# Four rows to a partition in the last phase, and a scatter that starts with its first pair

## The chip, the cores and the metric

The kernel runs on one NeuronCore of a Trainium2 chip. The metric is the device time of one execution in microseconds. A NeuronCore has five engines with an instruction stream each: TensorE (PE) multiplies matrices into PSUM, VectorE (DVE), ScalarE (ACT) and GpSimd (POOL) work element by element, SyncE (SP) issues copies. Copies between DRAM and SBUF run on 16 DMA engines; SP, ACT and POOL put them into a queue each, and an instruction waits for another engine or a copy by a semaphore's count. Indirect copies, whose row numbers come from a tile, are issued by POOL here.

## The reference

One layer on 8 sequences of 2048 tokens with 256 features, 16,384 tokens in all, in float32.

```
x1  = layernorm(x + mamba(x))          # selective scan, 16 states, inner width 512
xn  = x1 / rms(x1) * norm_weight
logits = xn @ router_weight.T + router_bias;  probs = softmax(logits)
idx = top_k(logits.T, 1024)            # each of 16 experts takes the 1024 tokens with its highest logits
h   = gelu(xn[idx] @ fc1.T + b1)       # 256 -> 1024
y   = h @ fc2.T + b2                   # 1024 -> 256
out = zeros.at[idx].add(y * gates);  gate_sums = zeros.at[idx].add(gates)
out = out / gate_sums  where gate_sums > 0
result = layernorm(x1 + out)
```

A token can be taken by several experts or by none, so the experts' results are added into rows of x1.

## The kernel before

Three functions put three stages one behind the other, each in blocks of their own; at the end of a block all engines meet before the next one begins. The **Mamba phase** (`mamba_phase`) works through 32 chunks of 512 tokens and writes to DRAM the rows of x1, a table of normalised rows with their probabilities, and the router's logits. It loads each chunk of x twice: as `xT`, features on partitions, 4 KB in a row to a partition (L254), and as `xk`, tokens on partitions, in four rows of 1 KB (L258).

The **experts phase** (`experts_phase`) first finds, for each expert, the threshold of its 1024 tokens. Then it goes through the 16 experts with the five engines in a pipeline. DVE's `make_hots` compares slots with counters (a one-hot of 128 x 16384 values, L1409), PE's `make_list` (L1271) and `fold_list` turn it into a list of row numbers, `idx`, on 128 partitions by 8 columns. POOL gathers the rows of the table in eight indirect copies (`gather`, L1493) and one number for each row in eight more (`gather_inv`, L1502). PE transposes them (`turn`), and computes `fc1` (L1306) and `fc2` (L1318). The result of `fc2` comes in 8 blocks of 128 tokens, two to a pair, so four pairs (PAIRS) to an expert: for each pair DVE adds the bias (`add_bias`, L1460), ACT multiplies by the gate into the tile `give` (`times_gate`, L1377) and raises the semaphore `given` by one. POOL's `scatter` (L1512) then adds the 8 blocks to the rows of x1 in DRAM, with one indirect copy a block, each raising `added`.

The order on an engine is the order in which its program is written. POOL's is, for each expert e: `gather` and `gather_inv` of expert e + 1, then `scatter` of e. `scatter` waits until all copies of the scatter before have landed (two experts can add to the same row), then for all four pairs of its own expert. The last expert has no gather ahead of its scatter. After it POOL waits for all scatters to land:

```python
                experts(pool, body)
                pool.wait_ge(added, E * 16 * KT)
```

The **last phase** (`final_phase`) normalises the rows of x1 in 32 pieces of 512 rows, 512 KB each, with four buffers. SP loads a piece (L1575) as soon as ACT has finished with the buffer's last piece; DVE takes statistics of four groups (L1591, L1595, L1598), POOL the power -0.5 (L1625), DVE the shift (L1604), ACT applies scale and shift (L1638) and issues the store of the piece (L1642). In DVE's program the shift of a piece stands behind the statistics of the next:

```python
                    for r in range(R + 1):
                        if r < R:
                            combine(i, r)
                        if r:
                            shift_of(i, r - 1)
```

`rows_of` gives the DRAM side of loads and stores. Before the change a piece's row number is q * 128 + p for partition p and group q, so that a partition's four groups lie 128 rows apart, 1 KB each.

Of the kernel before, what the change touches and what calls it, by code (L numbers as in the profile page):

```python
# [7 lines left out]
P = 128  # L8
CH = 512
Q = CH // P  # L10
# [35 lines left out]
def wait(eng, sem, count):  # L46

    if isinstance(count, int):
        count = Count(None, 0, count)
    assert count.per == 0 or count.base >= 1  # L50
    if count.per or count.base > 0:
        eng.wait_ge(sem, count.value())  # L52
# [941 lines left out]
def experts_phase(nc, d):  # L994
# [20 lines left out]
    with ExitStack() as ctx:  # L1015
# [3 lines left out]
        def sem(name):  # L1019
            return ctx.enter_context(nc.semaphore(name))  # L1020
# [11 lines left out]
        with ExitStack() as ctx2:  # L1032
# [31 lines left out]
            with nc.Block() as block:  # L1064
                @block.sync
                def _(sp):
                    sp.dma_start(lg[:], d["logits"][:, CH:].rearrange("e (j t) -> e j t", j=J)).then_inc(tk_in, 16)
                    for dst, src in ((same, "same"), (before, "before"), (ident, "ident"), (ident_h, "ident_h")):
                        sp.dma_start(dst[:], d[src]).then_inc(tk_in, 16)
                    sp.dma_start(probs[:], d["table"][CH:, D:].rearrange("(b p) e -> p b e", p=P)).then_inc(probs_in, 16)  # L1070
# [140 lines left out]
        turned, turn_copied, fc1_made, gelu_made, fc2_made, bias_added, given, added, waited = (  # L1211
            sem("turned"), sem("turn_copied"), sem("fc1_made"), sem("gelu_made"), sem("fc2_made"),
            sem("bias_added"), sem("given"), sem("added"), sem("waited"))
        inv_ops, inv_turned, inv_copied, inv_stored, inv_gathered = (
            sem("inv_ops"), sem("inv_turned"), sem("inv_copied"), sem("inv_stored"), sem("inv_gathered"))
        PAIRS = -(-KT // 2)
# [8 lines left out]
        def experts(eng, body):  # L1225


            for par in range(2):
                body(Count(None, 0, par), par, False)
            with eng.Fori(0, E // 2 - 2) as i:  # L1230
                for par in range(2):
                    body(Count(i, 2, par + 2), par, False)
            for par in range(2):
                body(Count(None, 0, E - 2 + par), par, par == 1)

        NC2 = 6
        with nc.Block() as block:
# [246 lines left out]
            @block.gpsimd  # L1484
            def _(pool):
                def gather(e, par):
                    wait(pool, idx_ops, (e + 1) * 2)
                    if e.per or e.base > 1:
                        wait(pool, turned, (e + -1) * TURNS)
                        wait(pool, gates_made, (e + -1) * 1)  # L1490
                    pool.sem_inc(waited, 1)
                    for q in range(KT):
                        pool.indirect_dma_start(  # L1493
                            out=rows[:, par, q, :], out_offset=None, in_=d["table"],
                            in_offset=bass.IndirectOffsetOnAxis(ap=idx[:, par, q:q + 1], axis=0)).then_inc(gathered, 16)

                def gather_inv(e, par):
                    if e.per == 0 and e.base == 0:
                        pool.wait_ge(inv_stored, 32)
                        pool.sem_inc(waited, 1)  # L1500
                    for q in range(KT):
                        pool.indirect_dma_start(  # L1502
                            out=inv_own[:, par, q:q + 1], out_offset=None, in_=d["inv"],
                            in_offset=bass.IndirectOffsetOnAxis(ap=idx[:, par, q:q + 1], axis=0)).then_inc(inv_gathered, 16)

                def scatter(e, par):
                    if e.per or e.base:
                        wait(pool, added, e * (16 * KT))
                    wait(pool, given, (e + 1) * PAIRS)
                    pool.sem_inc(waited, 1)  # L1510
                    for q in range(KT):
                        pool.indirect_dma_start(  # L1512
                            out=d["x1"], out_offset=bass.IndirectOffsetOnAxis(ap=idx[:, par, q:q + 1], axis=0),
                            in_=give[:, par, q, :], in_offset=None,
                            compute_op=ALU.add).then_inc(added, 16)

                gather(Count(None, 0, 0), 0)
                gather_inv(Count(None, 0, 0), 0)

                def body(e, par, last):  # L1520
                    if not last:
                        gather(e + 1, 1 - par)
                        gather_inv(e + 1, 1 - par)
                    scatter(e, par)

                experts(pool, body)
                pool.wait_ge(added, E * 16 * KT)


def final_phase(nc, d):  # L1530
# [5 lines left out]
    with ExitStack() as ctx:  # L1536
# [29 lines left out]
            return Count(None, 0, 0) if i is None else Count(i, 1, 1)  # L1566

        def rows_of(t, c):
            return t.rearrange("(c q p) d -> c p q d", q=Q, p=P)[c.value()]

        with nc.Block() as block:
            @block.sync
            def _(sp):
                def load(c, r):
                    sp.dma_start(x1[:, r], rows_of(d["x1"], c + 1)).then_inc(loaded[r], 16)  # L1575

                for r in range(R):
                    load(Count(None, 0, r), r)

                with sp.Fori(0, NI - 1) as i:  # L1580
                    for r in range(R):
                        wait(sp, normed, Count(i, R, r + 1))
                        load(Count(i, R, R + r), r)
# [45 lines left out]
            @block.scalar  # L1629
            def _(act):  # L1630
                def body(i):
                    for r in range(R):
                        c = number(i, r)
                        wait(act, shifted, c + 1)
                        if i is not None:
                            wait(act, left[r], turn(i) * 16)
                        for q in range(Q):
                            op = act.activation(out[:, r, q, :], x1[:, r, q, :], ACT.Identity,  # L1638
                                                scale=rstd[:, r, q:q + 1], bias=shift[:, r, q:q + 1])
                        op.then_inc(normed, 1)  # L1640
                        wait(act, normed, c + 1)
                        act.dma_start(rows_of(d["out"], c), out[:, r]).then_inc(left[r], 16)  # L1642

                rounds(act, body)
                for r in range(R):
                    act.wait_ge(left[r], 16 * NI)
# [81 lines left out]
```

## Time and profile before

| | us |
|---|---|
| median of three runs | 5282.06 (5280.05 to 5289.94) |
| the profiled execution | 5277.26, its span 5275.5 |
| Mamba phase, from the span's start | about 3964 |
| thresholds and set-up of the first expert | about 3964 to 4200 |
| experts | about 4200 to 5162 |
| last phase | 5162.7 to 5275.5 |

The page's busy times, and its slices of the span (40, each 132 us; a digit is the busy share in tenths):

```profile
PE 4703.6 (89%) x22170; PEld 2920.5 (55%) x22170; DVE 3920.5 (74%) x4943; ACT 3440.9 (65%) x5547; POOL 3843.5 (73%) x1394
...
PE   6999999999999999999999999999981399999990
...
POOL 3787888888777888887888888888850167777753
PEclk8999999999999999999999999999995699999995
DMA  1111111112111111111111111111111133323328
```

PE is the matrix multiplications, PEld the loads of their stationary side, which lie beside them. PEclk is the granted clock in tenths; DMA is the mean busy share of the 16 DMA engines. The slices before the last eight are the Mamba phase and the thresholds, the next seven the experts, and the last slice is mostly the last phase. Queue names: q1 is SP's, q10 ACT's, q0 POOL's.

### The profile page before, as it was taken

The page shows a single profiled execution, that of the slowest core. Times are in us where ns is not written, and L with a number is a line of the kernel's source. Part 1 is how long each engine was busy: PE and PEld are TensorE (multiplying, and loading weights), DVE is VectorE, ACT ScalarE, POOL GpSimd, SP SyncE. Part 2 cuts the span into 40 slices and gives each one's busy share as a digit, 9 for nine tenths or more (in the row PEclk, how much of TensorE's full clock was granted, in tenths as well). Part 3 has the DMA queues.
Part 4 walks back from the last instruction along what each step waited for, and adds up shares of the span by engine and source line. Part 5 has one row for each costly group of instructions (what it writes and reads, how often), then busy time and mean ns, then how long its engine had stood idle before and what let it go on. Part 6 is the DMA issues. An engine that isn't in the chain of part 4 may idle for free. (4 is left out here: it accounts for less than half of the span.)

```text
span 5275.5 us, 73356 instructions
## 1 busy us (share of the span) xinstructions
PE 4703.6 (89%) x22170; PEld 2920.5 (55%) x22170; DVE 3920.5 (74%) x4943; ACT 3440.9 (65%) x5547; POOL 3843.5 (73%) x1394
## 2 busy tenths in 40 slices
PE   6999999999999999999999999999981399999990
PEld 3555555555555555555555555555551266666660
DVE  1898888889888888888888888888876633343324
ACT  3788788878778777887888777788860122232225
POOL 3787888888777888887888888888850167777753
PEclk8999999999999999999999999999995699999995
DMA  1111111112111111111111111111111133323328
GB/s 48 57 50 57 50 57 50 54 57 69 50 50 57 49 57 50 49 61 61 59 49 57 50 49 57 50 62 55 65 41 22 44 69 75 84 67 74 73 45 262
DMA packets 172965, 322.46 MB, mean 61 GB/s; under 512 B 36776, under 2 KB 142444, under 8 KB 151708
## 3 DMA queue, kind: packets, MB, share of 16 engines
q1 hardware_dynamic: 127004, 266.34, 15.5%
q0 software_dynamic: 28672, 34.69, 4.2%
q10 hardware_dynamic: 16896, 16.78, 0.9%
q8 instruction: 175, 2.87, 0.2%
q14 instruction: 218, 1.79, 0.1%
HBM read 246.28 MB, written 71.47 MB: 60 GB/s over the span
## 5 line engine op out<-in xcount | busy, mean ns | idle before, releaser
L932 POOL TENSOR_TENSOR sb_h<-sb_dtu,sb_b_row 128x2048 f32<-128x2048 f32 x512 | 2317.7, 4540 | 559.7 <-PE hT_ps L423 555.4
L805 DVE TENSOR_TENSOR_SCAN sb_h<-da_ps,sb_state,sb_h 128x512 f32<-128x512 f32 x1536 | 1909.0, 1272 | 117.5 <-ACT da_ps L638 98.5
L638 ACT ACTIVATE da_ps<-sb_dt,sb_a_neg 128x512 f32<-128x512 f32 x2050 | 1391.7, 688 | 180.7 <-DVE sb_h L805 160.0
L423 PEld LDWEIGHTS hT_ps<-sb_ident,sb_h 128*128 128x128 f32 x8208 | 991.1, 143 | 816.3 <-issue 472.3
L423 PE MATMUL hT_ps<-sb_ident,sb_h 128*128 128x128 f32 x8208 | 1195.5, 279 | 122.5 <-ACT sb_chT L648 95.9
L429 PE MATMUL sum_ps<-sb_chT,sb_ident 128*128 128x512 f32 x2052 | 1138.6, 641 | 8.6 <-ACT sb_chT L648 8.1
L648 ACT ACTIVATE sb_chT<-hT_ps,sb_cT 128x512 f32<-128x512 f32 x1026 | 702.5, 685 | 380.3 <-PE hT_ps L423 375.1
L821 DVE SCALAR_TENSOR_TENSOR sb_yT<-hT_ps,sb_cT,sb_yT 128x512 f32<-128x512 f32 x1026 | 752.9, 734 | 141.4 <-PE hT_ps L423 137.2
L805 DVE TENSOR_TENSOR_SCAN sb_h<-da_ps,sb_h 128x512 f32<-128x512 f32 x512 | 607.5, 1212 | 171.0 <-POOL sb_h L932 100.5
L360 PE MATMUL f_ps<-sb_u,sb_conv_d 128*128 128x512 f32 x1088 | 536.2, 593 | 0.0
L429 PEld LDWEIGHTS sum_ps<-sb_chT,sb_ident 128*128 128x128 f32 x2052 | 340.5, 200 | 333.4 <-ACT sb_chT L648 221.0
L1512 POOL DMA_INDIRECT rows_x<-sb_give,sb_idx x128 | 433.4, 3386 | 113.6 <-ACT sb_give L1377 74.3
L1318 PE MATMUL o_ps<-sb_w,sb_hT 128*128 128x256 f32 x2048 | 452.6, 381 | 0.0
L1306 PE MATMUL h_ps<-sb_xeT,sb_w 128*128 128x512 f32 x1024 | 442.4, 593 | 0.0
L1318 PEld LDWEIGHTS o_ps<-sb_w,sb_hT 128*128 128x128 f32 x2048 | 387.0, 191 | 51.5 <-issue 0.7
L1493 POOL DMA_INDIRECT sb_rows<-rows_table,sb_idx x128 | 125.2, 978 | 367.9 <-DVE sb_idx L1429 300.3
L1460 DVE TENSOR_TENSOR sb_yb<-o_ps,sb_b 128x512 f32<-128x512 f32 x64 | 44.3, 692 | 445.9 <-PE o_ps L1318 445.9
L1366 ACT ACTIVATE sb_hT<-h_ps,sb_b 128x512 f32<-128x512 f32 x256 | 184.5, 721 | 245.9 <-PE h_ps L1306 245.9
L1377 ACT ACTIVATE sb_give<-sb_yb,sb_gates 128x256 f32<-128x256 f32 x128 | 58.0, 500 | 432.6 <-DVE sb_yb L1460 432.6
L1306 PEld LDWEIGHTS h_ps<-sb_xeT,sb_w 128*128 128x128 f32 x1024 | 194.1, 191 | 236.9 <-issue 236.9
L1409 DVE TENSOR_TENSOR sb_hot_lo<-sb_slot_lo,sb_iota_lo 128x16384 bf16<-128x16384 bf16 x16 | 275.6, 17223 | 0.0
L352 PE MATMUL f_ps<-sb_xT,sb_w_in 128*128 128x512 f32 x544 | 260.0, 603 | 16.4 <-DVE sb_d_diag L877 16.4
(161 smaller groups left out, 5227.4 us busy)
## 6 DMA issues: line engine op xcount, KB each, us to landing
sb_b_row<-b_rows SPq DMA_DIRECT2D x130, 1024.0 KB, 4.8
sb_w<-in_W SPq DMA_DIRECT2D x32, 1024.0 KB, 6.4
rows_table<-sb_row SPq DMA_DIRECT2D x33, 544.0 KB
sb_xT<-in_xT SPq DMA_DIRECT2D x34, 512.0 KB, 4.2
sb_xk<-in_x SPq DMA_DIRECT2D x33, 512.0 KB, 4.1
rows_x<-sb_xk SPq DMA_DIRECT2D x33, 512.0 KB
sb_x_f<-rows_x SPq DMA_DIRECT2D x32, 512.0 KB, 5.2
out<-sb_out_f ACTq DMA_DIRECT2D x32, 512.0 KB, 5.7
```

Source lines behind the costliest of these rows:

```text
L360: mm = pe.matmul(front("conv", m), conv_d[:, m, k, :], u[:, m, k:k + CH], start=k == 0, stop=k == TAPS - 1, skip_group_check=True)
L423: t = pe.transpose(hT_ps[:, 0 if q in ON_ACT else 1, m * P:(m + 1) * P], h[:, slot, m, q * P:(q + 1) * P], ident[:])
L429: pe.matmul(sum_ps[:, q - 2, :], ident[:], chT[:, q - 2, :], start=False, stop=last, skip_group_check=True).then_inc(summed.sem, 1)
L638: act.activation(da_ps[:, m % 2, :], dt[:, slot, m, :], ACT.Exp, scale=a_neg[:, m, n:n + 1]).then_inc(decayed.sem, 1)
L648: act.activation(chT[:, q - 2, :], hT_ps[:, 0, :], ACT.Copy, scale=cT[:, slot, q, n:n + 1]).then_inc(scaled.sem, 1)
L805: dve.tensor_tensor_scan(h[:, n % 4, m, :], da_ps[:, m % 2, :], h[:, n % 4, m, :], before, ALU.mult, ALU.add).then_inc(scanned.sem, 1)
L821: dve.scalar_tensor_tensor(yT[:, slot, q, :], hT_ps[:, 1, :], cT[:, slot, q, n:n + 1], yT[:, slot, q, :], ALU.mult, ALU.add).then_inc(adde ...
L932: pool.tensor_tensor(h[:, n % 4], dtu[:, slot], b_row[:, n // GN % 2, n % GN, :].unsqueeze(1).to_broadcast([P, M, CH]), ALU.mult).then_inc ...
L1306: mm = pe.matmul(h_ps[:, n % 2, 0:HW], w1[:, par, k, f * P:(f + 1) * P], xeT[:, par, k, hf * HW:(hf + 1) * HW], start=k == 0, stop=k == KD ...
L1318: mm = pe.matmul(o_ps[:, n % 2, q % 2, :], hT[:, f, q * P:(q + 1) * P], w2[:, par, f, :], start=f == 0, stop=f == FT - 1)
L1409: dve.tensor_tensor(hot_lo[:], lo.unsqueeze(3).to_broadcast([P, NB, J, P]), iota_lo[:].unsqueeze(1).unsqueeze(1).to_broadcast([P, NB, J, P ...
L1512: pool.indirect_dma_start(out=d["x1"], out_offset=bass.IndirectOffsetOnAxis(ap=idx[:, par, q:q + 1], axis=0), in_=give[:, par, q, :], in_o ...
```

## The change

`scatter` waits for the pair that a block belongs to ahead of each second block, and no longer for all four pairs at its start. In the last phase `rows_of` gives each partition four rows that follow each other in DRAM, so that its load and its store are one piece of 4 KB for a partition. Load and store use the same `rows_of`, and each row is normalised by itself.

```diff
--- before.py
+++ after.py
@@ -1506,9 +1506,11 @@
                 def scatter(e, par):
                     if e.per or e.base:
                         wait(pool, added, e * (16 * KT))
-                    wait(pool, given, (e + 1) * PAIRS)
-                    pool.sem_inc(waited, 1)
+                        pool.sem_inc(waited, 1)
                     for q in range(KT):
+                        if q % 2 == 0:
+                            wait(pool, given, e * PAIRS + (q // 2 + 1))
+                            pool.sem_inc(waited, 1)
                         pool.indirect_dma_start(
                             out=d["x1"], out_offset=bass.IndirectOffsetOnAxis(ap=idx[:, par, q:q + 1], axis=0),
                             in_=give[:, par, q, :], in_offset=None,
@@ -1566,7 +1568,7 @@
             return Count(None, 0, 0) if i is None else Count(i, 1, 1)
 
         def rows_of(t, c):
-            return t.rearrange("(c q p) d -> c p q d", q=Q, p=P)[c.value()]
+            return t.rearrange("(c p q) d -> c p q d", q=Q, p=P)[c.value()]
 
         with nc.Block() as block:
             @block.sync
```

## Rows read from the trace of the kernel before

**Rows 1.** Busy times of two stretches: engine busy (x instructions), PEclk, DMA share, GB/s.
```profile
4300.00:4400.00 100.00, 100.00 (x590) 64.22 (x588) 42.64 (x19) 32.85 (x52) 78.76 (x39) 1.00 0.33 76
5200.00:5275.00 75.00, 0.00 (x0) 0.00 (x0) 42.69 (x209) 46.31 (x90) 21.14 (x21) 0.50 0.94 307
```

**Rows 2.** Timeline of the last expert's end: start us, us, engine, work [idle before].
```profile
5132.93 0.91 ACT L1377 ACTIVATE sb_give<-sb_yb,sb_gates 128x256 f32<-128x256 f32 x2 [6.00 <-DVE sb_yb L1460]
...
5139.84 0.91 ACT L1377 ACTIVATE sb_give<-sb_yb,sb_gates 128x256 f32<-128x256 f32 x2 [6.00 <-DVE sb_yb L1460]
...
5141.53 1.55 POOL L1512 DMA_INDIRECT rows_x<-sb_give,sb_idx  x1 [41.25 <-ACT sb_give L1377]
...
5154.56 1.56 POOL L1512 DMA_INDIRECT rows_x<-sb_give,sb_idx  x1 [0.30 <-issue]
```

**Rows 3.** Instructions of L1237, the experts' block end: duration ns, start us.
```profile
L1237 POOLq COMPARE_BRANCH  x1: 41/41/41, 5158.4 to 5158.4; - x1
...
L1237 POOLq DRAIN  x1: 3972/3972/3972, 5158.5 to 5158.5; - x1
```

**Rows 4.** The chain of waits in the last phase: start us, us, what.
```profile
5162.73 3.94 DMA sb_x_f<-rows_x
...
5246.00 5.25 DMA sb_x_f<-rows_x
...
5253.54 2.08 ACT sb_out_f L1638 x4
...
5256.40 2.08 ACT sb_out_f L1638 x4
...
5258.65 6.12 DMA sb_x_f<-rows_x
```

**Rows 5.** Timeline of ACT in the last phase.
```profile
5170.98 2.07 ACT L1638 ACTIVATE sb_out_f<-sb_x_f,sb_shift_f,sb_rstd_f 128x256 f32<-128x256 f32 x4 [30.24 <-DVE sb_shift_f L1604]
...
5198.62 2.07 ACT L1638 ACTIVATE sb_out_f<-sb_x_f,sb_shift_f,sb_rstd_f 128x256 f32<-128x256 f32 x4 [0.81 <-DVE sb_shift_f L1604]
...
5201.49 2.07 ACT L1638 ACTIVATE sb_out_f<-sb_x_f,sb_shift_f,sb_rstd_f 128x256 f32<-128x256 f32 x4 [0.79 <-DVE sb_shift_f L1604]
...
5269.83 2.07 ACT L1638 ACTIVATE sb_out_f<-sb_x_f,sb_shift_f,sb_rstd_f 128x256 f32<-128x256 f32 x4 [0.70 <-ACT sb_out_f L1638]
```

**Rows 6.** Timeline of POOL, DVE and PE in two of the middle experts.
```profile
4966.88 1.61 POOL L1512 DMA_INDIRECT rows_x<-sb_give,sb_idx  x1 [2.49 <-ACT sb_give L1377]
...
4966.90 17.23 DVE L1409 TENSOR_TENSOR sb_hot_lo<-sb_slot_lo,sb_iota_lo 128x16384 bf16<-128x16384 bf16 x1
...
5025.90 17.22 DVE L1409 TENSOR_TENSOR sb_hot_lo<-sb_slot_lo,sb_iota_lo 128x16384 bf16<-128x16384 bf16 x1
...
5026.27 18.35 POOL L1512 DMA_INDIRECT rows_x<-sb_give,sb_idx  x1 [2.54 <-ACT sb_give L1377]
...
5052.03 2.14 PE L1271 MATMUL quarter_ps<-sb_hot_lo,sb_where 128*16 128x128 bf16 x128
...
5063.25 1.02 POOL L1493 DMA_INDIRECT sb_rows<-rows_table,sb_idx  x1 [5.62 <-DVE sb_idx L1429]
```

**Rows 7.** DMA landings of L1575 (last phase), L254 (xT) and L258 (xk).
```profile
DMA to landing us min/median/max: 3.9/5.2/6.8
...
DMA to landing us min/median/max: 3.3/4.2/5.1
...
DMA to landing us min/median/max: 3.7/4.1/5.0
```

**Rows 8.** Busy times: load of xT, load of xk, last phase.
```profile
99.00:99.50 0.50, 0.50 (x6) 0.32 (x4) 0.00 (x0) 0.48 (x2) 0.50 (x1) 1.00 1.02 410
...
100.00:101.00 1.00, 0.54 (x2) 0.00 (x0) 0.00 (x0) 0.59 (x1) 1.00 (x1) 1.00 1.09 387
...
5201.00:5202.00 1.00, 0.00 (x0) 0.00 (x0) 0.37 (x4) 0.51 (x2) 0.61 (x1) 0.50 1.08 385
```

## The prediction

> **What bounds the kernel now.** I read the page's slices first: TensorE runs at nine tenths or more through the Mamba stage and again through the experts, and nothing of it is left in the last slices, where the DMA share climbs. Then the busy times by stretch: in a stretch of the experts TensorE is busy 100.00 of 100 us at the full clock, in the last 75 us it does nothing, no engine is much over half busy, and the DMA engines are at 0.94 [rows 1]. So inside the experts only TensorE's work counts, and the change adds none there. What can move is the seam between experts and last phase, and the last phase itself.
>
> The seam: ACT writes the last pair of blocks of the last expert from 5139.84 to 5140.75, and only then does POOL begin that expert's eight scatters, at 5141.53; the last is issued at 5154.56 [rows 2]. POOL sees all of it landed and branches at 5158.4, then sits in a DRAIN of 3.97 us to 5162.5 [rows 3], and SP issues the first load of the last phase at 5162.73 [rows 4]. Every other engine has been idle since 5140.75.
>
> The last phase: 32 pieces, each loaded (512 KB), normalised by DVE, POOL and ACT, and stored (512 KB). In the chain of waits one round from load to load takes 5258.65 - 5246.00 = 12.65 us, of which the load is 5.25 and the rest 7.40 [rows 4]. A round is four pieces: DVE takes the shift of a piece only after the statistics of the next, so the chain goes load of piece c+1, DVE, ACT on c, ACT on c+1, load of c+5. ACT's first and last starts are 98.85 us apart [rows 5], 3.19 us for each of 31 steps; where nothing holds it back, ACT needs 2.87 (5198.62 to 5201.49). The last phase is therefore bound by the round, and the round by how long a load takes.
>
> **The change, part by part.**
>
> *The scatter in pairs.* In the last expert ACT's pairs come 6.91 us apart (5132.93, 5139.84), the eight scatters 1.86 us apart (5141.53 to 5154.56, seven steps) [rows 2]. Two scatters, 3.7 us, go into the 6.9 between pairs, so POOL has issued six when the fourth pair comes, at 5140.75. It then issues two in place of eight: the last begins at 5143.39 in place of 5154.56, 11.17 us earlier. Landing, branch, DRAIN and first load follow as before. What of this could differ is the DRAIN, whose length no row explains: from gone (3.97 us more) to long enough to eat the gain (-11.2). I take it as unchanged, since no step between issue and branch changes.
>
> The three added waits and increments of an expert cost POOL at most the 0.78 us that the present one takes from ACT's end to the first issue. In the last expert only the one before the fourth pair counts, and it stands where the old one stood. In the other experts the pairs have long been written, but the last, when POOL comes from the gathers; its scatter can begin up to the 2.54 us sooner that POOL idles there [rows 6]. Behind it on POOL stand the gathers for the expert after the next, and POOL waits 5.62 us for their indices anyway. Cost there: nothing, as TensorE hides it; if that cover went, 4 x 0.78 us for each of 15 experts, 47 us at the very most.
>
> *Pieces of 4 KB.* The bytes, instructions and arithmetic are the same; a 512 KB copy becomes 128 pieces in place of 512. The issue costs nothing new. The trace has both kinds of piece: x's transposed chunk comes in 4 KB pieces, the plain chunk in 1 KB ones, and their medians from issue to landing are 4.2 and 4.1 us, with little else running [rows 7]. So the fixed part of a load does not care, and the smallest landing in the last phase, 3.9, is near it; its median there is 5.2, because stores and other loads share the engines. What can shrink is that share. In rate, half a microsecond of 4 KB pieces shows 410 GB/s, a microsecond of 1 KB pieces 387, and a microsecond of loads and stores mixed in the last phase 385 [rows 8]: 1 KB pieces have a ceiling at 387, and 4 KB pieces go at least 6% above it.
>
> The Trainium skill speaks against expecting much here: "DMA: Bandwidth & Descriptors", section "Why small descriptors are slow (HBM only)", puts the loss at about three bus cycles a packet and holds joining packets worth it only at 256 B or less. By its beats, 4 x (32 + 3) against 128 + 3, the estimate is 7% more rate for 4 KB, and the trace's 410 over 387 agrees with that; by its advice the sum would lose its second term.
>
> The two bounds: if the DMA engines were the only limit, 33.55 MB would take 86.7 us at 387 and 81.8 at 410, a gain of 4.9. If only the round counts, a load shares the engines with one store, 1.049 MB, 2.71 us at 387 and 2.56 at 410, a gain of 0.15 in each of 31/4 rounds, 1.2 in all. The share of 0.94 says that both hold in part, so I take 3. Further out: a loss, if 4 KB pieces hold up each other (priced among the rivals), and a gain of 9.9 us at the most, when ACT becomes the bound: 31 x 2.87 = 89.0 in place of 98.85.
>
> *Sum*: 11.2 + 3 = 14.2 us less. On the profiled execution (5275.5 of span, 5277.26 in all) that is 5263.1; the median of the three runs is 5282.06, 4.8 above it, and 14.2 below that is 5267.9. I forecast 5268.
>
> **The rivals.**
>
> *Piece size does not matter.* For it: the full microseconds of the last phase already show 385, and lone loads land alike. Against it: the 410. Then only the scatter counts: 5282.1 - 11.2 = 5271.
>
> *ACT becomes the bound.* The load in the chain has to fall from 5.25 to 11.48 - 7.40 = 4.1 us. For it: 4 KB loads landed in 4.2 [rows 7]. Against it: those had the engines to themselves. Then 11.2 + 9.9 = 21.1 less, 5261. A loss by the larger pieces would be of such a size too, with the other sign: a load slower by 0.5 us a round costs 3.9, 5275.
>
> *The seam does not follow the scatter.* If the DRAIN ends when it ended before, only the 3 us are left: 5279. For it: 3.97 us with no work beside them. Against it: it starts right behind the branch.
>
> *The slower one: the earlier scatter gets in DVE's way.* In the middle experts DVE's one-hot (17.22 us) holds up whichever scatter is issued beside it: the one at 5026.27 took 18.35 us in place of 1.56 [rows 6]. The Trainium skill, "SBUF — State Buffer", section "Who interferes with whom", says of the port pair that the two engines share that it is an exclusive lock, held by whichever starts first for its whole instruction; the scatter now starts first. As the rows have it: the one-hot ends at 5043.12 and TensorE takes it up at 5052.03, so there are 8.9 us, less two short DVE instructions, before TensorE waits. Were the one-hot held until all eight scatters are issued, 8 x 1.86 = 14.9 us, TensorE would wait some 7 us in each of 14 experts: 98 less 14 is 84 us slower, 5366. It decides from five scatters ahead on. Against it: the scatter at 4966.88 began 0.02 us before a one-hot, which took 17.23 as always, and it was the next scatter that was stretched [rows 6]. One issue ahead can hold the one-hot by 1.6 us, far under the slack.
>
> **How the numbers follow.** Forecast 0.42, piece size without effect 0.25, ACT-bound 0.20, seam held 0.09, slower by the one-hot 0.04. The range takes in the first three with the spread of the runs (5280.05 to 5289.94 before): down to ACT-bound less 3 us, 5258, up to scatter alone plus 5, 5276; outside lie the seam held and the one-hot, with what noise adds. 0.2% is 10.6 us, about what a measurement of this kernel tells from no change: faster means under 5271.5. That has nearly all of ACT-bound (0.20), most of the forecast (0.37 of 0.42), a little over half of scatter alone (0.13), together 0.70; slower is the one-hot's 0.04; the rest, 0.26, is the same. The scatter alone lies on the border, so the size of the second term decides the word.
>
> **What would show it.** In the timeline of the last expert: six scatters before ACT's last pair ends and two behind it, the last beginning some 2.6 us after that end, and SP's first load some 11 us closer to ACT's last pair (22.0 us behind it now). POOL's DRAIN near 4 us. In the middle experts: TensorE still 100 of 100, the one-hot 17.2. In the last phase: packets of q10 at about a quarter of their number, a load's median landing near 4.9 in place of 5.2, ACT's steps near 3.1, full microseconds above 387 GB/s. Wrong would be: landings of 5.2 again (piece size without effect), ACT steps of 2.9 (ACT-bound), a longer DRAIN (seam), or TensorE waiting for the one-hot.

## The result, and the profile after

The changed kernel takes 5267.35 us in the median of ten runs (5255.44 to 5276.08), the kernel before 5282.79 in ten (5278.25 to 5291.16): a ratio of 0.9966 with a 95% interval of 0.9955 to 0.9976. The medians are 15.4 us apart, the ratio stands for 18, its interval for 13 to 24. The forecast was 5268, within 5258 to 5276.

The profiled execution after has a span of 5254.5 us in place of 5275.5. Of these 21.0 us the change accounts for two parts, read from three points in each trace:

| | before | after |
|---|---|---|
| start of ACT's last pair of the last expert | 5139.84 | 5137.20 |
| from there to the first load of the last phase | 22.89 | 11.67 |
| from the first load to the end of the span | 112.8 | 105.6 |

The seam gives 11.2 us, the last phase 7.1 in this execution. The 2.6 us ahead of both lie within the spread of single executions: between the profiled executions below, that first point lies anywhere from 5132.3 to 5153.2.

The timeline of the last expert's end and, below it, the instructions of the block's end, after (as [rows 2] and [rows 3] of before):

```profile
5137.20 0.91 ACT L1377 ACTIVATE sb_give<-sb_yb,sb_gates 128x256 f32<-128x256 f32 x2 [6.00 <-DVE sb_yb L1460]
...
5132.00 1.55 POOL L1514 DMA_INDIRECT rows_x<-sb_give,sb_idx  x1 [2.69 <-ACT sb_give L1377]
5133.86 1.56 POOL L1514 DMA_INDIRECT rows_x<-sb_give,sb_idx  x1 [0.30 <-issue]
5138.90 1.55 POOL L1514 DMA_INDIRECT rows_x<-sb_give,sb_idx  x1 [3.49 <-ACT sb_give L1377]
5140.76 1.56 POOL L1514 DMA_INDIRECT rows_x<-sb_give,sb_idx  x1 [0.30 <-issue]
...
L1237 POOLq COMPARE_BRANCH  x1: 41/41/41, 5144.5 to 5144.5; - x1
...
L1237 POOLq DRAIN  x1: 3972/3972/3972, 5144.7 to 5144.7; - x1
```

Scatters go out in pairs between ACT's pairs, and two are left when the last pair comes; the DRAIN has kept its 3972 ns to the nanosecond.

The last phase: the packets of ACT's queue before and after, its copies (name, count, size, median us to landing), one round of the chain of waits, and ACT's timeline, after ([rows 7], [rows 4] and [rows 5] of before):

```profile
q10 hardware_dynamic: 16896, 16.78, 0.9%
...
q10 hardware_dynamic: 4608, 16.78, 0.8%
...
sb_x_f<-rows_x SPq DMA_DIRECT2D x32, 512.0 KB, 4.6
out<-sb_out_f ACTq DMA_DIRECT2D x32, 512.0 KB, 4.8
...
5148.87 3.22 DMA sb_x_f<-rows_x
...
5200.09 4.78 DMA sb_x_f<-rows_x
...
5207.15 2.08 ACT sb_out_f L1640 x4
...
5209.91 2.08 ACT sb_out_f L1640 x4
...
5212.16 4.98 DMA sb_x_f<-rows_x
...
5156.40 2.08 ACT L1640 ACTIVATE sb_out_f<-sb_x_f,sb_shift_f,sb_rstd_f 128x256 f32<-128x256 f32 x4 [18.29 <-DVE sb_shift_f L1606]
...
5173.52 2.08 ACT L1640 ACTIVATE sb_out_f<-sb_x_f,sb_shift_f,sb_rstd_f 128x256 f32<-128x256 f32 x4 [0.70 <-ACT sb_out_f L1640]
...
5176.28 2.07 ACT L1640 ACTIVATE sb_out_f<-sb_x_f,sb_shift_f,sb_rstd_f 128x256 f32<-128x256 f32 x4 [0.69 <-ACT sb_out_f L1640]
...
5180.11 2.07 ACT L1640 ACTIVATE sb_out_f<-sb_x_f,sb_shift_f,sb_rstd_f 128x256 f32<-128x256 f32 x4 [1.75 <-DVE sb_shift_f L1606]
...
5249.14 2.07 ACT L1640 ACTIVATE sb_out_f<-sb_x_f,sb_shift_f,sb_rstd_f 128x256 f32<-128x256 f32 x4 [0.66 <-ACT sb_out_f L1640]
```

A load lands in 4.6 us in place of 5.2, a round takes 12.07 in place of 12.65, and ACT's 31 steps 92.74 in place of 98.85. ACT now runs at its own pace of 2.76 us (2.80 at most) in 22 of the 31 steps (5173.52 to 5176.28) and waits longest once in four, for the round (3.83, 5176.28 to 5180.11). Before, that pace was 2.87 (2.90 at most) and 16 of the 31 steps went at it: the issue of a store takes ACT a median of 365 ns in place of 467.

### The profile page after: what moved, and what is told of

It reads as the page before. It is cut to its first block and busy times, and to the rows that moved or that the text cites. A ratio compares the mean times of both kernels' runs of the same rounds, so it can differ in the third digit from the quotient of the medians.

```text
span 5254.5 us, 73455 instructions
## 1 busy us (share of the span) xinstructions
PE 4703.0 (90%) x22170; PEld 2919.3 (56%) x22170; DVE 3920.6 (75%) x4943; ACT 3440.7 (65%) x5547; POOL 3826.9 (73%) x1394
## 5 line engine op out<-in xcount | busy, mean ns | idle before, releaser
L805 DVE TENSOR_TENSOR_SCAN sb_h<-da_ps,sb_state,sb_h 128x512 f32<-128x512 f32 x1536 | 1909.2, 1272 | 118.7 <-ACT da_ps L638 99.3
L1514 POOL DMA_INDIRECT rows_x<-sb_give,sb_idx x128 | 416.6, 3255 | 71.0 <-issue 41.6
```

Source lines behind the costliest of these rows:

```text
L805: dve.tensor_tensor_scan(h[:, n % 4, m, :], da_ps[:, m % 2, :], h[:, n % 4, m, :], before, ALU.mult, ALU.add).then_inc(scanned.sem, 1)
L1514: pool.indirect_dma_start(out=d["x1"], out_offset=bass.IndirectOffsetOnAxis(ap=idx[:, par, q:q + 1], axis=0), in_=give[:, par, q, :], in_o ...
```

## The experiments

In the whole kernel a few microseconds of the last phase are small against the spread of the runs, so its length is read from the profile, from its first load to the span's end. The runs m1 to m5 leave out the other phases and hold the last phase alone, many times in one execution; there it is read from one first load to the next (for the last one to the span's end), with the meeting of the engines between two.

**e1: the scatter alone.** The changed kernel with the old order of rows:

```diff
-            return t.rearrange("(c p q) d -> c p q d", q=Q, p=P)[c.value()]
+            return t.rearrange("(c q p) d -> c p q d", q=Q, p=P)[c.value()]
```

> The scatter in pairs alone; the last phase keeps its 1 KB pieces. Theory (the two parts add, and the seam follows the scatter): from ACT's last pair of the last expert to the first load of the last phase 11.7 us in place of 22.9, the last phase from its first load to the span's end about 112.8 us as before, so some 11 us less in the time, ratio 0.9979. Rival (the last phase gains because it starts at another point of the periodic dips in DMA rate, or the scatter's earlier end leaves the DMA engines emptier): the last phase is shorter by several us here too, and the time is 14 us or more below.

Measured: 5268.21 us (nine runs) against 5281.36, ratio 0.9974 (0.9963 to 0.9986). ACT's last pair starts at 5147.15; the chain's first load of the last phase:

```profile
5158.92 3.88 DMA sb_x_f<-rows_x
```

11.77 us from the one to the other, and 112.5 from there to the end of the span, 5271.4. The theory holds in both lengths; the seam alone gives its 11 us, and the last phase gains nothing from it.

**e2: the pieces alone.** The kernel before with the new order of rows (the second hunk of the change only).

> The 4 KB pieces alone; the scatter waits for all four pairs as before. Theory (the larger pieces give the last phase its gain): the seam stays 22.9 us, the last phase takes about 105.6 us in place of 112.8, ratio 0.9986. Rival (the two parts need each other): the last phase stays near 112.8, or the sum of this run's and the scatter's gain misses 18 us by more than 4.

Measured: 5284.28 us (eleven runs), ratio 1.0 (0.9989 to 1.0011): no gain that the runs can tell. The seam is 22.87 us. The last phase, from its first load to the span's end at 5286.1:

```profile
5176.03 3.96 DMA sb_x_f<-rows_x
```

110.1 us in place of 112.8, with loads landing in 5.1. The same instructions took 105.6 in the changed kernel's profile; so one execution doesn't measure the second part, and the 7.1 us read above are at the lucky end (e7 below, with the same last phase, has 108.8). The expected ratio of 0.9986 lies just outside the interval; 0.9992, which m1's 4.1 us below would make, lies inside. By the times the rival's second sign is met: nothing here and e1's 0.0026, 13.7 us, miss the 18 by 4.3. With intervals of some 6 us to each side that decides nothing; m1 shows that the pieces gain without the scatter.

**e3: neighbouring rows in 1 KB pieces.** The changed kernel; unused bytes after each row of the tiles keep a partition's rows from joining:

```diff
-        x1 = sb("x1_f", [P, R, Q, D])
-        out = sb("out_f", [P, R, Q, D])
+        x1 = sb("x1_f", [P, R, Q, D + 8])[:, :, :, 0:D]
+        out = sb("out_f", [P, R, Q, D + 8])[:, :, :, 0:D]
```

> The changed kernel, but each row of 1 KB in the two tiles of the last phase is followed by 32 unused bytes, so that a partition's four rows are still neighbours in DRAM and each piece is 1 KB again (512 pieces a copy). Theory of piece size: the gain of the last phase goes, about 112.8 us, loads land in 5.2 us, ACT's issue of a store is 0.47 us again. Rival (what helps is that a partition's rows lie together in DRAM): the last phase stays near 105.6 us and loads land in 4.6.

Measured: 5274.35 us (ten runs), ratio 0.999 (0.998 to 0.9999); the last phase runs from 5154.47 to 5274.8, 120.3 us, with loads landing in 6.0 and ACT's issue of a store at 568 ns. Neither theory: the order with 1 KB pieces is not as good as before but 7.5 us worse.

**e4: pieces of 2 KB.** The changed kernel with `"(c h p q) d -> c p h q d"`, h = 2 and q = 2, and the tiles viewed the same way.

> The changed kernel with two neighbouring rows to a piece (2 KB, 256 pieces a copy), two pieces to a partition. Theory (a fixed cost for each piece): from 1 KB to 2 KB half the pieces go, from 2 to 4 KB another quarter, so two thirds of the gain of 7.1 us are there: last phase about 108 us, full microseconds near 400 GB/s, ACT's issue between 0.37 and 0.47. Rival (a threshold at 4 KB): near 112.8. Rival (all is had at 2 KB): 105.6.

Measured: 5269.53 us (six runs), ratio 0.9976 (0.9964 to 0.9988); the last phase runs from 5152.70 to 5268.4, 115.7 us, loads land in 5.4. Again outside all that was expected: in this one execution longer than with 1 KB pieces in the old order. So the change carries two effects in one line: the pieces get larger, and rows taken together become neighbours in DRAM. The next runs part them.

**m1: three sizes taking turns.** The kernel's phases are replaced by a copy of x to x1 and 15 last phases:

```diff
-    mamba_phase(nc, d)
-    experts_phase(nc, d)
-    final_phase(nc, d)
...
+            sp.dma_start(d["x1"], d["x"]).then_inc(copied, 16)
+            sp.wait_ge(copied, 16)
+    final_phase(nc, d, kind="one", no=0)
+    final_phase(nc, d, kind="four", no=1)
+    final_phase(nc, d, kind="two", no=2)
...
```

> The last phase by itself: the Mamba and the expert phase are left out, x1 is a copy of x, and the last phase runs 15 times in one execution, taking turns between pieces of 1 KB in the order of before, 4 KB, and 2 KB (two neighbouring rows), five of each, so that all three meet the same state of the memory. Its length is read from the first load to the end of the block. Theory A (a fixed cost for each piece): 4 KB shortest, some 5 us under 1 KB, 2 KB between them at two thirds of that. Theory B (rows that a partition takes next to each other in DRAM make the reads stall, and larger pieces only make up for it): 1 KB about 112.6, 2 KB longest at 115, 4 KB about 108. Theory C (4 KB and 1 KB are alike and single executions differ by chance): all three overlap within the spread of their five.

SP's timeline, one row for the loads of each last phase (start of the first, time to the last), the first three of fifteen:

```profile
57.34 97.43 SPq L1584 DMA_DIRECT2D sb_x_one<-rows_x  x32
171.19 94.29 SPq L1584 DMA_DIRECT2D sb_x_four<-rows_x  x32
282.94 97.96 SPq L1584 DMA_DIRECT2D sb_x_two<-rows_x  x32
```

From row to row, over all fifteen: 1 KB 113.1 to 115.2, mean 114.0; 4 KB 108.5 to 111.8, mean 109.9; 2 KB 113.0 to 117.1, mean 114.8. 4 KB gains 4.1 us, clear of both spreads; 2 KB gains nothing. This is Theory B at smaller distances; that 2 KB is longer than 1 KB, as it has it, the spreads leave open.

**m3: the order at 1 KB.** Four turns each of the old order, neighbouring rows in gapped tiles ("near"), and the old order in gapped tiles ("apart").

> As the run of sizes, with 1 KB pieces only and 12 last phases, four each of: the order of before in gapless tiles; four neighbouring rows to a partition in tiles with 32 unused bytes after each row; rows 128 apart in such tiles. Theory A (only the size of a piece counts): all three alike, but for the longer issue of a copy into gapped tiles (0.54 us seen against 0.37), about 113, 115, 115. Theory B (neighbouring rows cost something of their own): the second about 120, the third with the first or little above.

```profile
57.61 97.98 SPq L1584 DMA_DIRECT2D sb_x_one<-rows_x  x32
172.02 104.78 SPq L1584 DMA_DIRECT2D sb_x_near<-rows_x  x32
294.58 97.22 SPq L1584 DMA_DIRECT2D sb_x_apart<-rows_x  x32
```

Means over four: 113.9, 121.5 and 114.3. Theory B: neighbouring rows at 1 KB cost 7 us, and the gaps cost nothing. The longer issue is not parted from the order: SP issues a "near" load in a median of 543 ns and an "apart" one, into the same gapped tile, in 373, as in the old order; ACT's stores take 567 and 467. By an estimate from these medians that is 0.27 us in each of 31/4 rounds, some 2 of the 7 us.

**m5: one side at a time.** Four turns each of 4 KB both ways, 4 KB loads with 1 KB stores, the reverse, and 1 KB both ways, neighbouring rows throughout.

> As the run of sizes with four buffers, stores on ACT and neighbouring rows throughout; 16 last phases, four each of: 4 KB pieces both ways; 4 KB loads and 1 KB stores; 1 KB loads and 4 KB stores; 1 KB both ways. Gaps of 32 bytes in the tile make the 1 KB pieces. Theory (what the pieces repay is reading: only loads stall): 110, 112, 119, 121. Rival (what they repay is rate, the same on both sides): 110, 115, 115, 121.

```profile
57.56 93.94 SPq L1584 DMA_DIRECT2D sb_x_four<-rows_x  x32
167.64 97.89 SPq L1584 DMA_DIRECT2D sb_x_bigload<-rows_x  x32
283.15 100.44 SPq L1584 DMA_DIRECT2D sb_x_bigstore<-rows_x  x32
400.49 102.56 SPq L1584 DMA_DIRECT2D sb_x_near<-rows_x  x32
```

Means: 109.3, 116.0, 115.8 and 118.7. The sides are alike, as the rival has it, so it is not a matter of reading alone; most of the 9.4 us comes only with both sides large. The last of the four took 121.5 in m3, so the same variant differs by 2.8 us between two executions.

**m2: more buffers, stores on SP.** 4 KB pieces, five turns each. Eight buffers are `R = 8`; with the stores on SP the store of a piece goes out right behind the load that the same wait releases (shown as e11 below has it; the stores of the last pieces, behind the loop, are left out):

```diff
                         wait(sp, normed, Count(i, R, r + 1))
                         load(Count(i, R, R + r), r)
+                        store(Count(i, R, r), r)
...
-                        wait(act, normed, c + 1)
-                        act.dma_start(rows_of(d["out"], c), out[:, r]).then_inc(left[r], 16)
```

> As the run of sizes, with 4 KB pieces only and 20 last phases, five each of: four buffers as in the changed kernel; eight buffers; four buffers with the stores issued by SP in place of ACT; eight buffers with the stores issued by SP. Theory (the round of waits through a load binds, with ACT close behind): eight buffers reach ACT's own pace of 2.76 us a piece, about 98 us; stores on SP with four buffers about 103; both together are bound by the copies, 33.55 MB at 390 to 410 GB/s and some 8 us at the ends, 90 to 94. Rival (the DMA engines bind already): all four within 3 us of the changed kernel's 105.6 to 110.

Measured: four buffers 109.4, eight 98.7, four with SP's stores 109.8, both together 86.5. What ACT waits for, over five turns each (busy us, mean ns; idle before and what ended it), what DVE waits for loads in the first turn of both together (us, times, longest), and busy times in a stretch of that turn (the last two columns are DMA share and GB/s):

```profile
L1656 ACT ACTIVATE sb_out_four<-sb_x_four,sb_shift_f,sb_rstd_f 128x256 f32<-128x256 f32 x640 | 331.7, 588 | 216.1 <-DVE sb_shift_f L1622 186.9 <-ACT sb_out_four L1656 29.2
L1656 ACT ACTIVATE sb_out_eight<-sb_x_eight,sb_shift_f,sb_rstd_f 128x256 f32<-128x256 f32 x640 | 331.7, 588 | 161.1 <-ACT sb_out_eight L1656 75.2 <-DVE sb_shift_f L1622 71.5 <-DMA sb_x_eight<-rows_x 12.3
L1656 ACT ACTIVATE sb_out_sp<-sb_x_sp,sb_shift_f,sb_rstd_f 128x256 f32<-128x256 f32 x640 | 327.4, 588 | 222.6 <-DVE sb_shift_f L1622 222.3
L1656 ACT ACTIVATE sb_out_spe<-sb_x_spe,sb_shift_f,sb_rstd_f 128x256 f32<-128x256 f32 x640 | 329.4, 588 | 94.7 <-DVE sb_shift_f L1622 76.4 <-DMA sb_x_spe<-rows_x 12.2
...
DVE sb_stats_f L1609 <- DMA sb_x_spe<-rows_x: 3.5, 1, 3.5
...
400.00:440.00 40.00, 34.00 (x174) 34.55 (x68) 17.11 (x17) 1.00 1.03 419
```

Some 61 us of each row's idle time are the five starts, before a first piece is there. With four buffers ACT waits more than 1.2 us for DVE's shift 40 times in 160 pieces, 74.5 us in all: that is the round, once in four pieces. With eight it has no such wait left behind the starts and goes at the pace that its own stores leave it. The theory of the round holds, but two numbers missed. Stores on SP alone were expected at 103 and gave nothing: ACT's steps get shorter, but it then waits longer for the round (38 waits of more than 1.2 us, 127.6 in all), and the loads, now in one queue with the stores, land in a median of 5.6 us in place of 4.9. Both together came out under the expected 90 to 94, and it is not the copies that set the pace, though they go at 419 GB/s over 40 us and land late (8.5 us): behind the start DVE waits for no load. It works through the pieces at its own pace, mostly 2.1 us each and 3.5 to 3.8 where the ring of eight begins anew (there the program has it wait for POOL's power); from the first piece's statistics to the last's that is 70.7 of the 86.5 us.

**m4: the sizes with the copies kept busy.** Eight buffers and SP's stores, four turns each.

> The last phase by itself as in the run of sizes (Mamba and experts left out, x1 a copy of x), now with eight buffers and the stores on SP, so that the copies have work waiting nearly all the time; 16 last phases, four each of: 1 KB in the order of before, 2 KB, 4 KB, and 1 KB pieces of neighbouring rows in tiles with 32 unused bytes after each row. Theory (what larger pieces give is rate): with 4 KB 86.5 us as measured with these buffers; 1 KB at its ceiling of 387 GB/s, 33.55 MB in 86.7 us and 6.4 at the ends, 93; 2 KB about 89; neighbouring 1 KB pieces above the order of before by the 7 us that they cost with four buffers, 100. Rival (the order's cost was latency, seen only where few loads wait): neighbouring 1 KB pieces at 93 as well.

Busy times over 40 us inside the first turn of each: 1 KB in the old order, 2 KB, 4 KB, 1 KB of neighbouring rows (the last two columns are DMA share and GB/s), and what DVE waits for loads in the turns of the first and the third (us, times, longest):

```profile
90.00:130.00 40.00, 31.61 (x156) 32.62 (x65) 16.10 (x16) 1.00 1.09 385
180.00:220.00 40.00, 34.01 (x173) 35.58 (x71) 17.11 (x17) 1.00 1.05 408
265.00:305.00 40.00, 34.22 (x174) 35.37 (x69) 17.55 (x18) 1.00 1.03 419
355.00:395.00 40.00, 31.70 (x159) 32.65 (x64) 15.82 (x17) 1.00 1.09 385
...
DVE sb_stats_f L1609 <- DMA sb_x_fullone<-rows_x: 7.9, 10, 3.8
...
DVE sb_stats_f L1609 <- DMA sb_x_fullfour<-rows_x: 4.0, 2, 3.5
```

Lengths: 93.1, 88.1, 86.4 and 93.5. With work always waiting the size of a piece sets the copies' rate, 2 KB has most of it, and the order costs nothing: the theory in its first three numbers, the rival in the fourth. The lengths show less than the rates: with 1 KB pieces the loads hold DVE up (2.7 us a piece towards the end of the first turn), with 4 KB it goes at its own 2.14 to the last piece, so that there the copies are off the path but for the start and the last stores.

**e7: who waits for the scatters.** The changed kernel; SP's program of the experts ends with the wait for the last scatters, POOL's no longer does:

```diff
                 experts(sp, body)
+                sp.wait_ge(added, E * 16 * KT)
...
                 experts(pool, body)
-                pool.wait_ge(added, E * 16 * KT)
```

> The changed kernel, but SP in place of POOL waits for the last scatters to land, so that POOL's DRAIN at the block's end no longer begins behind that wait. Theory (the DRAIN takes 3.97 us from POOL's last instruction, whatever the copies do): it ends about 4.1 us behind the last issue, the copies land 2.2 behind it, so the first load comes about 2 us earlier: 9.6 us after ACT's last pair in place of 11.7. Rival (the DRAIN waits for POOL's copies): it lasts longer, 6 us, and the first load stays at 11.7.

Measured: 5260.32 us (five runs) against 5281.18, ratio 0.9955 (0.9939 to 0.9971), which overlaps the changed kernel's interval. The last scatter's issue, POOL's DRAIN, SP's branch behind its wait, and the first load:

```profile
5135.90 1.56 POOL L1515 DMA_INDIRECT rows_x<-sb_give,sb_idx  x1 [0.30 <-issue]
...
L1237 POOLq DRAIN  x1: 8391/8391/8391, 5134.3 to 5134.3; - x1
...
L1237 SPq COMPARE_BRANCH  x1: 37/37/37, 5139.7 to 5139.7; - x1
...
5142.90 3.89 DMA sb_x_f<-rows_x
```

The first load comes 7.00 us behind the last issue in place of 8.11: 1.1 us of the hoped 2. The DRAIN is counted from before the last issue here and ends 3.0 us after SP saw the copies land; what it waits for, neither theory says. That stays open.

**e11: all together, in the whole kernel.** The changed kernel with the edits of m2 (eight buffers, SP's stores) and e7.

> The whole layer: the changed kernel with eight buffers in the last phase, its stores on SP, and SP's wait for the last scatters in place of POOL's. Theory (the last phase by itself is what the whole kernel shows): last phase 86.5 us in place of 105.6 to 110, first load 10.6 us after the start of ACT's last pair in place of 11.7, the time some 24 us under the changed kernel's, about 5243, ratio 0.9925. Rival (behind the experts' scatters the last phase meets rows in another state, or is slowed by its start): 95 us or more, ratio above 0.994.

Measured: 5237.43 us (four runs, 5235.61 to 5238.64) against 5285.68, ratio 0.9909 (0.9892 to 0.9925). The span ends at 5236.8, the last phase begins here:

```profile
5151.85 3.69 DMA sb_x_f<-rows_x
```

85.0 us in place of 112.8 before (86.5 expected), and 10.59 behind the start of ACT's last pair (5141.26), as expected. It beats both kernels, although a load now takes 8.2 us to land: with eight buffers the landing is off the path, and DVE sets the pace as in m2, 2.13 us a piece.

## Why the prediction was right, and where it was not

*The scatter.* Right in mechanism and size: 11.17 us predicted, 11.22 in the profile, 11.1 in e1 (22.89 less 11.77). The step that was taken on trust, the DRAIN, kept its 3.97 us, so the seam follows the scatter and that rival falls. That is luck in part, as no row gave a reason for its length: in e7, where it begins earlier, it is 8391 ns.

*The middle experts.* The added waits cost nothing there: from 4300 to 4400 us TensorE is busy 100.00 of 100 us after as before. The scatter does get ahead of the one-hot, mostly by two copies; timelines of POOL and DVE after ([rows 6] before):

```profile
4904.59 1.81 POOL L1514 DMA_INDIRECT rows_x<-sb_give,sb_idx  x1 [0.30 <-issue]
4906.70 16.82 POOL L1514 DMA_INDIRECT rows_x<-sb_give,sb_idx  x1 [0.30 <-issue]
...
4904.86 17.22 DVE L1409 TENSOR_TENSOR sb_hot_lo<-sb_slot_lo,sb_iota_lo 128x16384 bf16<-128x16384 bf16 x1
```

The scatter that begins 0.27 us ahead of the one-hot passes in 1.81 us, the next is issued 1.84 us into it and waits it out, and the one-hot keeps its 17.22. The slower rival falls. The Trainium skill ("SBUF — State Buffer", "Who interferes with whom") says of the shared port pair that the one that starts first holds out to its end; the rows agree where the one-hot starts first (bar two scatters, one before and one after, issued 0.01 us behind it, which passed in 1.62 and 1.55). Where the scatter starts first, they don't show the one-hot held, and the measurement decides: beside twelve of the one-hots after, a scatter began 0.03 to 0.27 us ahead and ran on for 1.5 us or so, and the one-hot took 17.22 or 17.23 as always. So the 1.6 us that the prediction allowed for one issue ahead did not come either.

*The pieces.* 3 us predicted; 4.1 in m1, where the sizes take turns in one execution; 2.7 to 7.1 in single profiles of the whole kernel. The size is near, the working less so, in three points. First, the prediction put the issue at no new cost; it fell from 467 to 365 ns on ACT's queue, and ACT's pace with it from 2.87 to 2.76; a round's chain holds one such step, so by an estimate (0.11 us in each of 31/4 rounds) 0.9 of the 4.1 us is this. Second, it took the pieces' size for the only thing that changes. At four buffers the new order of the rows by itself, with the longer issue that comes with it, costs 7 us (m3: 121.5 against 114.3), and the size gives back 9 (m5) to 12 (m3's 121.5 against m1's 109.9); the 4.1 is the difference of these, and that it came out near 3 is in part luck. Third, its picture of a round that binds was right (m2: with four buffers ACT waits for the shift once in four pieces, with eight no more), though moving the stores off ACT, which by that picture should gain, changed nothing; and more was to be had from breaking the round than from the pieces: 10.8 us with eight buffers, 22.9 with SP's stores added.

*The rate.* 410 GB/s over 387, read from half a microsecond of another stage, is borne out over 40 us: 419 over 385. The Trainium skill's count of bus cycles ("DMA: Bandwidth & Descriptors", "Why small descriptors are slow (HBM only)") gave an estimate of 7%; the runs show 9% in rate. Its advice that joining packets pays only at 256 B or less, carried over to larger pieces as the prediction did, doesn't hold here: with eight buffers and SP's stores it is 6.7 us of 93.1 from 1 to 4 KB (m4), and the measurement decides. The rival built on it, that the size does not matter, falls with m1 and m4, though in the whole kernel's time alone (e2) it could not be told from the forecast.

*ACT becomes the bound.* It does not. Even in the one execution of 105.6 us a round's 12.07 us are 1.03 more than four of ACT's steps at its own pace (4 x 2.76 = 11.04), though its mean step of 2.99 lies between the forecast's sign, 3.1, and this rival's, 2.9. In m2 the waits for the round stand once in every four pieces, and eight buffers, which take them away, give 10.8 us.

## What to carry to other kernels

When a one-line change of a copy's layout does two things (size of a piece, order of the rows), test each by itself; here they pull against each other, and with four buffers a size between the two ends gained nothing. In a ring of buffers, look first at which wait closes the round: with four buffers the copies' rate was not on the path for its full worth, and twice the buffers gave more than the better copy. When the round is broken, ask again what binds: here it was then DVE's pace. Where the effect is smaller than the spread of whole runs, put the stage alone into one kernel and let the variants take turns in it.

## What the runs showed of the hardware that I had not expected

- Four neighbouring rows of 1 KB to a partition, with four loads at most under way, take 7 us longer over 33.55 MB than rows 128 apart (121.5 against 114.3), of which some 2 us may be the longer issue (the estimate of m3); with eight buffers and the stores on SP the two are alike (93.5 and 93.1). Why is not settled.
- Loads and stores mixed keep 419 GB/s over 40 us with 4 KB pieces, 408 with 2 KB, 385 with 1 KB (m4).
- SP needs 333 ns to issue a copy of 128 pieces, 373 for 512 pieces or for 256, and 543 for 512 pieces of neighbouring rows into the gapped tile; rows 128 apart into the same gapped tile take 373 (medians of the last phase's loads with four buffers).
- POOL's DRAIN at the end of the experts is 3972 ns in all six whole kernels in which POOL waits for the scatters, whether two or eight were issued last, and 8391 and 8427 in the two in which SP waits; at the end of the last phase, where POOL issues no copies, it is 0.98 to 0.99 us.
